# A selective scan whose input product moves from VectorE and GpSimd to ScalarE, GpSimd and turns on TensorE

### What does this kernel compute?

```python
xs = silu(conv(xc) + conv_b)
dtp, Bm, Cm = split(xs @ x_proj_w.T, [12, 12 + 64])
dt = softplus(dtp @ dt_proj_w.T + dt_proj_b)
A = -exp(A_log)                               # [384, 64]
def step(h, inp):                             # over the 192 tokens
    dA = exp(dt_t[:, :, None] * A)
    h = dA * h + dt_t[:, :, None] * B_t[:, None, :] * x_t[:, :, None]
    y_t = einsum('bdn,bn->bd', h, C_t)
y = (ys + xs * D) * silu(z)
out = x + y @ out_proj_w.T
# then layernorm, router, and for each of 64 experts:
hmid = silu(x @ wg) * (x @ wu);  acc = acc + w[:, None] * (hmid @ wd)
```

### What does the change do?

The product of u and B is no longer made in the scan's layout. TensorE turns u once for each image, so that tokens lie on the partitions (128 and 64 of them); there the value of B for a state is one scalar for each partition. ScalarE scales the part of 128 tokens for each of the four states of a group (four copies of 384 elements for each three steps), GpSimd scales the part of 64 tokens, two states side by side (two multiplies of 384 elements). TensorE turns the results back into two PSUM banks (`spread`, six turns a step), where the scan reads them. The decay goes to SBUF in place of PSUM. The steps now go by group of states first and by chunk second, so y of three chunks is added up at once in PSUM and read once for each image. Only C is broadcast by DMA. Half an expert product (`gate_up`) stands between the two turns of a step, and the experts have two banks. They begin at step 16 and are spread over 42, 42 and 32 steps.

```diff
-QS = 8
-STEPS = 2 * NC * QS
+GROUPS = N // G4
+STEPS = NC * GROUPS
-DAS = 3
-XS = 4
+XS = 2
+DA = 3
+DT = 2
+Y_LAG = 2
+GS = 2
-ALONE = 5
-DVE_Q = (1, 3, 5, 7)
-MOE_FIRST = 14
-MOE_STEPS = (38, 38, 33)
+ALONE = 6
+MOE_FIRST = 16
+MOE_STEPS = (42, 42, 32)
...
 def where(s):
-    return s // (NC * QS), s // QS % NC, s % QS
+    return s // NC, s % NC
...
-        pD = [bank(f"pD{n}") for n in range(DAS)]
-        pV, pY, pG, pM, pF = bank("pV"), bank("pY"), bank("pG"), bank("pM"), bank("pF")
+        pX = [bank(f"pX{n}") for n in range(XS)]
+        pG = [bank(f"pG{n}") for n in range(GS)]
+        pYa, pYb, pM, pF = bank("pYa"), bank("pYb"), bank("pM"), bank("pF")
...
+            def turn_u(b, cs):
...
+                for c in cs:
+                    o, at = turned_bank(b, c), (c - cs[0]) * 256
+                    for r in range(2):
+                        mm = pe.matmul(o[:, at + r * 128:at + r * 128 + 128], u[:, c, r * TA:r * TA + 128], idn[:, :],
+                                       start=True, stop=True, is_transpose=True)
+                mm.then_inc(s["uT_done"], len(cs))
...
+            def spread(v, e):
+                G, c = v // NC, v % NC
+                at, slot = 2 * v + e, G % DT
+                pe.wait_ge(s["dT_act"], spread_before(G, c, e, 2))
+                pe.wait_ge(s["dT_pool"], spread_before(G, c, e, 1))
+                if at >= XS:
+                    pe.wait_ge(s["scan_done"], at - XS + 1)
+                o, ch = pX[at % XS], slice(c * 128, (c + 1) * 128)
+                for a in range(2):
+                    pe.matmul(o[:, a * T:a * T + TA], dT[:, slot, 2 * e + a, ch], idn[:, :], start=True, stop=True,
+                              is_transpose=True, skip_group_check=True)
+                pe.matmul(pair(o)[:, :, TA:T], dT[:, slot, 4 + e, ch], idn[:, :], start=True, stop=True,
+                          is_transpose=True, skip_group_check=True).then_inc(s["x_made"], 1)
...
                 for st in range(STEPS):
                     v = b * STEPS + st
-                    add_y_at(v)
+                    mb, k = MOE_AT.get(v, (0, PAIRS))
+                    if v + 1 < NB * STEPS:
+                        spread(v + 1, 0)
+                    if v >= Y_LAG:
+                        add_y(v - Y_LAG, 0)
                     for w in beside:
                         w.upto(2 * st)
+                    if k + 1 < PAIRS:
+                        gate_up(mb, k + 1, 0)
+                    if v + 1 < NB * STEPS:
+                        spread(v + 1, 1)
+                    if k + 1 < PAIRS:
+                        gate_up(mb, k + 1, 1)
+                    if v >= Y_LAG:
+                        add_y(v - Y_LAG, 1)
                     if v in LAST_DOWN:
                         down(LAST_DOWN[v], PAIRS - 1)
-                    if v in MOE_AT:
-                        mb, k = MOE_AT[v]
-                        if k > 0:
-                            down(mb, k - 1)
-                        if k + 1 < PAIRS:
-                            gate_up(mb, k + 1)
-                    back_y_at(v)
+                    if 0 < k < PAIRS:
+                        down(mb, k - 1)
+                    if b > 0 and st in (2, 4):
+                        back_y(b - 1, (0, 1) if st == 2 else (2,))
...
-            def decay(v, e):
+            def decay(v):
...
+                if v >= DA:
+                    act.wait_ge(s["scan_done"], 2 * (v - DA) + 2)
+                for a in range(G4):
+                    n = g * G4 + a
+                    act.activation(da[:, v % DA, a * T + 1:(a + 1) * T], dt[:, b % 2, c, 1:T], ACT.Exp,
+                                   scale=aneg[:, c, n:n + 1]).then_inc(s["da_ready"], 1)
+
+            def scale_u(G, e, ch):
...
+                if G >= DT:
+                    act.wait_ge(s["x_made"], 2 * NC * (G - DT + 1))
                 for a in range(2):
+                    n = g * G4 + 2 * e + a
+                    act.activation(dT[:, G % DT, 2 * e + a, ch], uT[:, b % 2, 0, ch], ACT.Copy,
+                                   scale=bt[:, b % 2, n:n + 1]).then_inc(s["dT_act"], 1)
...
+                    if v in MOE_AT:
+                        gate_tanh(*MOE_AT[v])
+                    if v + 2 < NB * STEPS:
+                        decay(v + 2)
                     for w in beside:
                         w.upto(2 * st)
...
+                    if c < 2 and G + 1 < NB * GROUPS:
+                        scale_u(G + 1, c, slice(0, NC * 128))
...
-            def spread_u(v):
...
-            def product(v):
...
             def scan(v, e):
...
                 dve.wait_ge(s["da_ready"], 4 * v + 2 * e + 2)
-                at = slice(e * 2 * T, (e + 1) * 2 * T)
-                dve.tensor_tensor_scan(hs[:, v % HS, at], pD[(2 * v + e) % DAS][:, 0:2 * T], dbx[:, v % XS, at], 0.0,
+                dve.wait_ge(s["x_made"], 2 * v + e + 1)
+                dve.tensor_tensor_scan(hs[:, v % HS, at], da[:, v % DA, at], pX[(2 * v + e) % XS][:, 0:2 * T], 0.0,
                                        ALU.mult, ALU.add).then_inc(s["scan_done"], 1)
...
-            def product(v):
...
+            def scale_u(G, e, ch):
...
+                if G >= DT:
+                    pool.wait_ge(s["x_made"], 2 * NC * (G - DT + 1))
+                j = N + g * 2 + e
+                pool.tensor_scalar(dT[:, G % DT, 4 + e, ch], uT[:, b % 2, 1, ch], bt[:, b % 2, j:j + 1], None,
+                                   ALU.mult).then_inc(s["dT_pool"], 1)
```

More of the change, by code:

```diff
@@ L62, with spread_before @@
 LAST_DOWN = {moe_step(mb, PAIRS - 1) + 1: mb for mb in range(NB - 1)}
[L65 to L71, removed]
+def spread_before(G, c, e, each):
+    if G == 0:
+        return each * (2 * c + e + 1)
+    return each * (2 * NC + 2 * (G - 1) + e + 1)
 class Background:
@@ L200, in vit_mamba_moe @@
             front_mv tail_mv finish_mv front_p tail_p finish_p""".split()
-        names += [f"bc_loaded{q}" for q in range(QS)] + [f"rwb_loaded{j}" for j in range(2)]
+        names += [f"c_loaded{j}" for j in range(CB)] + [f"rwb_loaded{j}" for j in range(2)]
         names += [f"{w}_loaded{j}" for w in ("gu", "dn") for j in range(ER)]
@@ L225, in gate_bank, with back_tile, turned_bank, turns @@
         def gate_bank(mb, k):
-            return (pG, pD[0], pD[1], pD[2], pY)[k % ALONE] if mb == NB - 1 else pG
+            return (pG[0], pG[1], pX[0], pX[1], pYa, pYb)[k % ALONE] if mb == NB - 1 else pG[k % GS]
+        def back_tile(b, c):
+            return (pX[0], pX[1], pG[0])[c][:, 0:T] if b == NB - 1 else pF[:, c % 2 * T:c % 2 * T + T]
+        def turned_bank(b, c):
+            return pYb if b == 0 and c == 1 else pF
+        def turns(b):
+            return [(0,), (1,), (2,)] if b == 0 else [(0, 1), (2,)]
         def xs_groups(b):
@@ L311, in _ @@
                 load_dn(kk)
[L312 to L317, removed]
+            store_c(0)
+            for G in range(C_LEAD):
+                load_c(G)
             for b in range(NB):
@@ L326, in _ @@
                 for st in range(STEPS):
-                    hf, c, q = where(st)
+                    g, c = where(st)
                     for w in beside:
@@ L331, in _ @@
                         experts(*MOE_AT[b * STEPS + st])
-                    if c == NC - 1 and (b, hf) != (NB - 1, 1):
-                        load_bc(b + hf, 1 - hf, q)
+                    if c == 0 and b * GROUPS + g + C_LEAD < NB * GROUPS:
+                        load_c(b * GROUPS + g + C_LEAD)
                     for w in beside:
@@ L347, in front @@
             def front(b):
-                yield 28
+                p = b % 2
+                yield 32
                 weights_wait(pe, b, "w_embed")
@@ L388, in front @@
                         pe.wait_ge(s["xs_ready"], c + 1)
-                    mm = pe.matmul(pF[0:R, 0:T], xpw[:, c, 0:R], xs[:, b % 2, c, :], start=(c == 0), stop=(c == 2))
+                    mm = pe.matmul(pF[0:R, 0:T], xpw[:, c, 0:R], xs[:, p, c, 0:T], start=(c == 0), stop=(c == 2))
                 mm.then_inc(s["xp_done"], 1)
+                o = front_bank(b, pYb)
                 for c in range(NC):
-                    mm = pe.matmul(pF[:, T:2 * T], xpw[:, c, R:R + 128], xs[:, b % 2, c, :], start=(c == 0),
+                    pe.matmul(o[:, 384:448], xs[:, p, c, 0:TA], xpw[:, c, R:R + N], start=(c == 0), stop=(c == 2))
+                for c in range(NC):
+                    pe.matmul(o[:, 448:512], xs[:, p, c, TA:], xpw[:, c, R:R + N], start=(c == 0), stop=(c == 2))
+                for c in range(NC):
+                    mm = pe.matmul(o[0:N, T:2 * T], xpw[:, c, R + N:R + 2 * N], xs[:, p, c, 0:T], start=(c == 0),
                                    stop=(c == 2))
@@ L408, in front @@
                 mm.then_inc(s["dtp_done"], 1)
+                if b > 0:
+                    for n, cs in enumerate(turns(b)):
+                        yield 79 + 4 * n
+                        turn_u(b, cs)
+            def turn_u(b, cs):
```

(162 more changed lines are left out.)

314 lines of the change are left out of this document (144 added, 170 removed).

### What did one profiled run look like?

How to read it: one execution, slowest core, us unless ns; L and a number is a source line. 1 busy time by engine, 2 the same in 40 slices (tenths; PEclk the granted TensorE clock), 3 DMA queues, 4 the chain that set the end, 5 groups by cost and what they waited for, 6 DMA issues and landing times.

```text
span 766.4 us, 11384 instructions
## 1 busy us (share of the span) xinstructions
PE 580.0 (76%) x3464; PEld 519.8 (68%) x3464; DVE 623.7 (81%) x1112; ACT 365.1 (48%) x1030; POOL 602.2 (79%) x469
## 2 busy tenths in 40 slices
PE   4345478565768898778678898877679999959996
PEld 3234366454667887677567887776568889839995
DVE  1599798999888989998888988999888988834332
ACT  1345456656545465544545455545545555512111
POOL 0078999999979898888979888889979999923222
PEclk9655886657779999998769998999779999978999
DMA  7440170035027833394027832395028954204762
GB/s 182 147 199 0 39 279 19 0 148 192 2 63 228 289 93 94 119 304 149 9 71 244 266 90 86 112 311 150 9 73 254 290 147 133 84 15 135 201 185 71
DMA packets 51348, 104.99 MB, mean 137 GB/s; under 512 B 7340, under 2 KB 26488, under 8 KB 51288
## 3 DMA queue, kind: packets, MB, share of 16 engines
q1 hardware_dynamic: 49952, 103.95, 44.0%
q10 hardware_dynamic: 1336, 0.32, 0.3%
HBM read 103.06 MB, written 1.18 MB: 136 GB/s over the span
## 4 chain that ended last, share of the span: by engine, by line
PE 34%; DVE 29%; issue 17%; POOL 12%; ACT 5%; DMA 2%; ACTq 0%; DVEq 0%; POOLq 0%; SPq 0%
DVE hs L873 14%; PE pG L510 10%; PE pY L468 8%; POOL hc L1016 7%; PE pM L521 6%; DVE dbx L859 4%; PE pD L510 3%; POOL dbx L1006 3%; ACT pD L670 3%; DVE pV L801 3%; PE pF L413 2%; POOL hm L1026 1%; DMA convb<-conv_b 1%; DVE hm L880 1%; DVE u L813 1%
## 5 line engine op out<-in xcount | busy, mean ns | idle before, releaser
L1016 POOL TENSOR_TENSOR hc<-hs,bcb 128x768 f32<-128x768 f32 x192 | 347.3, 1814 | 57.9 <-DVE hs L873 45.6
L873 DVE TENSOR_TENSOR_SCAN hs<-pD,dbx 128x384 f32<-128x384 f32 x384 | 349.6, 939 | 6.6 <-POOL dbx L1006 3.4
L670 ACT ACTIVATE pD<-dt,aneg 128x191 f32<-128x191 f32 x768 | 287.0, 413 | 134.8 <-DVE hs L873 127.8
L468 PE MATMUL pY<-idn,hc 128*96 128x128 f32 x1536 | 239.7, 315 | 102.7 <-POOL hc L1016 87.4
L468 PEld LDWEIGHTS pY<-idn,hc 128*96 128x96 f32 x1536 | 202.9, 147 | 130.9 <-POOL hc L1016 110.3
L1006 POOL TENSOR_TENSOR dbx<-u,bcb 128x768 f32<-128x768 f32 x96 | 174.0, 1812 | 25.8 <-DMA bcb<-bc_dram 25.8
L510 PE MATMUL pG<-h1T,gu_w 96*128 96x192 f32 x824 | 162.1, 342 | 27.0 <-DVE hm L885 24.6
L510 PEld LDWEIGHTS pG<-h1T,gu_w 96*128 96x128 f32 x824 | 142.2, 199 | 39.1 <-issue 38.2
L521 PE MATMUL pM<-dn_w,hm 128*96 128x192 f32 x512 | 107.8, 335 | 9.3 <-POOL hm L1026 9.3
L1026 POOL TENSOR_TENSOR hm<-hm,rwb 128x192 f32<-128x192 f32 x128 | 76.6, 600 | 46.6 <-DVE hm L885 27.4
L683 ACT ACTIVATE gth<-pG 128x192 f32<-128x192 f32 x103 | 33.7, 327 | 140.6 <-PE pG L510 140.6
(11 more groups left out here) (116 smaller groups left out, 329.1 us busy)
## 6 DMA issues: line engine op xcount, KB each, us to landing
bcb<-bc_dram SPq DMA_DIRECT2D x64, 768.0 KB, 5.8
gu_w<-wgu SPq DMA_DIRECT2D x128, 192.0 KB, 3.8
dn_w<-wd SPq DMA_DIRECT2D x128, 96.0 KB, 2.9
rwb<-rw_dram SPq DMA_DIRECT2D x64, 192.0 KB, 3.9
xb<-x SPq DMA_DIRECT2D x4, 192.0 KB, 3.6
inw<-in_w SPq DMA_DIRECT2D x1, 576.0 KB, 4.8
out<-outb SPq DMA_DIRECT2D x4, 144.0 KB, 2.0
bc_dram<-bc SPq DMA_DIRECT2D x4, 96.0 KB, 1.7
```

The lines of the kernel that those rows point to most:

```text
L468: mm = pe.matmul(pY[0:TT, t * 128:(t + 1) * 128], hc[:, v % HC, a * T + t * TT:a * T + (t + 1) * TT], idn[:, :], start=(q == 0 and a == 0 ...
L670: act.activation(pD[(2 * v + e) % DAS][:, a * T + 1:(a + 1) * T], dt[:, b % 2, c, 1:T], ACT.Exp, scale=aneg[:, c, n:n + 1]).then_inc(s["da ...
L873: dve.tensor_tensor_scan(hs[:, v % HS, at], pD[(2 * v + e) % DAS][:, 0:2 * T], dbx[:, v % XS, at], 0.0, ALU.mult, ALU.add).then_inc(s["sca ...
L1016: pool.tensor_tensor(hc[:, v % HC], hs[:, v % HS], bcb[:, q, 1], ALU.mult).then_inc(s["hc_done"], 1)
```

### How fast was the old version?

| what | value |
|---|---|
| median of 3 runs | 765.09 us (764.57 to 766.38) |
| profiled execution, its own time | 768.34 us |
| its span | 766.4 us |
| granted TensorE clock, mean | 0.858 |
| TensorE busy | 580.0 us (76%) |
| VectorE busy | 623.7 us (81%) |
| ScalarE busy | 365.1 us (48%) |
| GpSimd busy | 602.2 us (79%) |
| products u B on GpSimd (L1006), 96 | 174.0 us, 1812 ns each |
| products u B on VectorE (L859), 96 | 90.5 us, 943 ns each |
| scans (L873), 384 | 349.6 us, 939 ns each |
| products with C on GpSimd (L1016), 192 | 347.3 us, 1814 ns each |
| a ScalarE pass over 128x384 (L624) | 490 ns |
| chain that ended last, by engine | PE 34%, DVE 29%, issue 17%, POOL 12%, ACT 5%, DMA 2% |

### Did it help?

Slower: a run takes 2.1% more time than it did.

The changed kernel takes 779.35 us, the median of four runs (774.03 to 785.26), against 765.6 us for the kernel before on the same chip. The ratio of the fast runs on record is 1.021, with a 95% interval of 1.015 to 1.027; the two medians by themselves give 1.018. The profiled execution has a span of 778.0 us.

What follows compares the result with a forecast made beforehand. VectorE and GpSimd bound the old kernel beside the experts, TensorE close behind; afterwards TensorE's in-order queue would. Sum: 765 + 35 - 15 + 4 - 2 = 787 us, raised to 792 for in-order waits, range 755 to 825.

Steps and rivals of the forecast that it cites:

- The experts alone at the end: Last image's experts running alone behind the last gated y: the prediction's sum had no term for this phase.
- Beside the experts, 150 us of TensorE work for 140 us, +35 us: Steps from the second block on: TensorE's added turns make 140 us take 150 us, +35 us up to 680.1 us.
- VectorE falls to 108 us, GpSimd to 105 us, ScalarE rises to 96 us, in 140 us: Busy times forecast for a 140 us stretch of steps with experts; none of these three engines would bind any more.
- The first image's steps give back 15 us: Block 0, without experts: VectorE binds at 94%, so losing its products gives back about 15 us.
- 4 us for the longer start and y turned back at the end: Start and end of the kernel: a longer start and y turned back only at the end cost about 4 us.
- 2 us back for y read once an image and for the second bank of the experts, 5 us more for waits in order: Single y read and second pG bank return perhaps 2 us; in-order waits of expert steps lift 787 to 792 us.
- The other side: VectorE alone sets the pace, 735 us: Steps with experts: fast turns at full clock leave VectorE's 108 us plus waits, kernel 735 us; faster had chance 0.2.

### Why was the prediction right in its direction, and by which errors?

The main cause of the slowdown, from 765.6 to 779.35 us, is not in the scan. The changed kernel raised the number of banks that the last image's experts use in turn from five to six, while their weights kept six slots. The gate weights then land late, TensorE stalls up to 3.1 us at a time, six times, and behind two of these stalls its granted clock falls (0.83 over ten microseconds). With five banks put back alone the kernel took 768.32 us in place of 779.35 us, and seven slots of weights with six banks gave 769.25 us; the old kernel with a sixth bank and nothing else took 777.68 us. So putting the banks back alone returns about 11 of the 13.75 us. What is left, 0.5% (0.2 to 0.8%), is all that the rest of the change costs on balance.

The prediction said 792 us (755 to 825), slower with 0.77. The kernel did become slower and stayed in the range, but the terms of the sum were wrong in both directions:

- *The experts alone at the end were left out of the sum.* The diff shows the new number of banks, and I gave the sum no term for it. It measured +13.2 us behind the last gated y. This is the step that missed the cause: the phase was taken as untouched because the product is not in it.
- *Beside the experts, 150 us of TensorE work for 140 us, +35 us.* Measured: 5.9 us less up to the last gated y, not 35 us more. That TensorE becomes the fullest engine was right: 400.9 of 420 us busy between 240 and 660 us, 349.6 before. The lines stand below, before first. Its weight loads, the second number, went from 318.1 to 377.1 us, 76 to 90%. The Trainium skill (Perfetto Trace Analysis, Identifying the Most-Contended Engine) holds the share of the loads to be the better sign of how near TensorE is to its limit than that of the products; here both rose, the products from 83 to 95%, so this case doesn't tell them apart. The size of the added work was off. TensorE's busy time per step rose by 0.39 us, from 349.6 / 120 = 2.91 to 400.9 / 121.5 = 3.30 us (240 and 243 scans counted between those times, two a step), where the 28 to 41 us for 39 steps that I took are 0.7 to 1.05 us. The clock went with it: 0.92 before, 1.00 after in that stretch, where I gave it 5% and let idle time take that back. And the added work went into time in which TensorE had been idle, 70 us of the 420 before and 19 after. With 252 turns more in the later images' steps the kernel took 16.5 us longer there, 0.065 us each, half of the 0.12 us that I read from sixteen in a row.
- *VectorE falls to 108 us, GpSimd to 105 us, ScalarE rises to 96 us, in 140 us.* Taking 18.0 from 127.7 us gives 109.7 and not 108. VectorE measured 112.7 us with 41 steps in the stretch for 39. GpSimd measured 124.5 us: its multiply of 384 elements takes 1.27 us and not the 0.6 to 0.9 us that I took from half a product of 768. Without those multiplies the kernel took 757.95 us, 21 us less than the changed kernel. ScalarE measured 101.5 us, its scaled copy 0.60 us in place of 0.49 us.
- *The first image's steps give back 15 us.* Measured: +1.3 us. VectorE did lose its products there, but GpSimd stayed full (88.9 of 100 us between 60 and 160 us, 91.9 before), again by its dear multiplies; without them these steps took 132.5 us in place of 142.1 us.
- *4 us for the longer start and y turned back at the end.* The first scan came 3.0 us later in the profiled runs. Between runs of the changed kernel and its variants that time moved from 36.8 to 43.2 us, so that part has the right sign and no sure size. y turned back at the end cost nothing that shows: with the five banks put back, the time behind the last gated y was 85.6 us, against 86.3 us before the change.
- *2 us back for y read once an image and for the second bank of the experts, 5 us more for waits in order.* No run shows either by itself.
- *The other side: VectorE alone sets the pace, 735 us.* It didn't: beside the experts TensorE (400.9 of 420 us) and GpSimd (377.1 us) were both fuller than VectorE (331.3 us).

```profile
240.00:660.00 420.00, 349.61 (x2219) 318.05 (x2219) 381.18 (x662) 220.62 (x634) 378.33 (x290) 0.92 0.53 159
```
```profile
240.00:660.00 420.00, 400.92 (x2980) 377.07 (x2978) 331.30 (x591) 300.08 (x803) 377.11 (x317) 1.00 0.41 121
```

The errors cancel in large part: 41 us too much beside the experts, against 16 us too little for the first image and 13 us missed at the end, leave the forecast some 12 us too high. That the kernel came out slower by more than a trifle was luck: without the change of the banks, which the sum didn't have, it would have been slower by 0.5%. The sum deserves no more trust than its terms.

### What carries over to other kernels?

When a diff changes a depth (banks in turn, slots, lead), follow the ring that feeds it. Here gate and down weights were asked for in one queue in order, so the weights of gate products that ran six pairs ahead with six slots were asked for some 3.2 us before they were due, and took 3.5 us to land (median), with two more loads ahead of them every fourth pair; a seventh slot, or one product less ahead, brought back the 11 us. Split a run into phases before you explain it; here the loss sat in the one phase that the rewritten product isn't in, and it hid that the rewrite itself was near break-even. Price an instruction by a row of its own form and engine: half a two-input product was no price for a multiply by a scalar.

### What did the runs show of the hardware?

- A VectorE multiply by a scalar, 128x384 from SBUF to SBUF, took 0.39 us when it began before GpSimd's product, and waited when it began beside one: 1.49 us, ending 0.21 us behind it; the median of the 132, six shorter ones among them, was 0.88 us. The Trainium skill (SBUF — State Buffer, two separate sides) says that GpSimd and a VectorE instruction in a two-port mode, or with two inputs in SBUF, share a pair of SBUF ports as an exclusive lock, and that the later one blocks; the trace agrees with a block, but doesn't show in which mode the multiply ran.
- GpSimd's multiply by a scalar of 128x384 took 1.27 us, the product of 128x768 with two inputs 1.82 us. That the first is so dear for its size was not explained by these runs.
- From 50 to 80 us TensorE ran nothing but turns in the changed kernel. Its granted clock was 0.50 up to 56 us, 0.60 from 56 to 58 us, and 1.00 from 58 to 80 us, with 14.3 of the last 20 us busy. The Trainium skill (TensorE: Matmul & The Clock Gate, PE-mode transpose) says that turns don't bring the full clock; here they brought and held it, and the measurement decides. Between 60 and 160 us, with most of TensorE's work turns in either kernel, the mean clock was 0.70 with 63.2 us busy before and 0.95 with 73.3 us busy after. The rise, and the first stretch behind it (TensorE alone, then every engine; the number behind the busy times is the clock):

```profile
54.00:56.00 2.00, 2.00 (x11) 0.50 0.00 0
56.00:58.00 2.00, 2.00 (x13) 0.60 0.15 51
58.00:60.00 2.00, 2.00 (x19) 1.00 0.41 154
```
```profile
60.00:80.00 20.00, 14.33 (x113) 11.60 (x112) 14.89 (x20) 18.49 (x50) 20.00 (x14) 1.00 0.13 41
```

- ScalarE's exponential of 128x191 took 413 ns into PSUM before the change and 444 ns into SBUF after it, from 380 to 520 us.
